# Query, key and value projections moved from a stage of their own into the attention tiles of a layer with a mixture of experts

## The chip, the cores and the metric

The program runs on one core of a Trainium2 chip. The metric is the device time of one execution in microseconds (us), lower is better. A profile of one further execution comes with it; its times count from the start of that execution's span. Engines are named as the profile names them: PE (TensorE matmuls), PEld (its weight loads), DVE (VectorE), ACT (ScalarE), POOL (GpSimd), SP (SyncE, which only issues DMAs here); a small q behind a name is that engine's queue.

## The reference, cut to what matters

```python
x = L0_attn_x                                   # 1 x 2048 x 256, float32
mod = silu(c) @ wmod                            # six vectors sa, ca, ga, sb, cb, gb
h = layernorm(x) * (1 + ca) + sa
q, k, v = split(h @ w_qkv.T)                    # 16 heads of 16
# window of 64: chunks of 64 queries look at the chunk before and their own, masked
attn = softmax(where(mask, q @ k.T / 4, -inf))
x = x + ga * ((attn @ v) @ w_out.T)
h = layernorm(x) * (1 + cb) + sb
# router: 4 of 16 experts a token by abs(u * silu(g)), softmax, bias
# every chosen expert: silu(h @ Wg.T) * (h @ Wu.T) @ Wd.T, times its weight; one shared expert
x = x + gb * (experts(h) + shared(h))
```

## The kernel before

Matmuls keep float32 accuracy by splitting an operand: ACT copies the high part (`hi`) in the matmul's format, DVE subtracts it from the source (`lo`), and the helper `three` (L109 is its matmul line) issues hi x hi, lo x hi and hi x lo for each of the two halves of the 256 columns. The program runs three stages, each a block of its own, and at the end of a block all engines wait for each other.

**Projection** (`project_qkv`). The 2048 rows are 16 tiles of 128 (64 rows of the first half of the sequence, 64 of the second) and 8 groups of two tiles. A group is loaded by SP, its moments and inverse deviation are made on DVE (`stats`: 16 short operations, the first L438, the last L123), ACT normalises it (L324), POOL multiplies and adds the modulation (`modulate`, L383 and L387), PE transposes it (L527, bank TH), ACT and DVE split it into `hT`, and POOL copies the last 64 columns of the group before in front of it (`carry_on`, L398), so that a chunk's keys lie beside those of the chunk before. PE then makes the queries (12 matmuls of 256 columns), the keys (12 of 384 columns, with the 64 carried) in banks QB, and the values tile by tile (24 of 256 columns, banks VB). ACT and DVE split queries and keys to `q_ev` and `k_ev`; SP stores them to DRAM (`q_scr`, `k_scr`). The loop over groups runs this 8 times. DVE makes constants and output weights in group 0 (`constants_and_out_weights`).

**Attention and routing** (`attention_and_routing`). For each tile n, queries and keys come back from DRAM (`load_queries`, `load_keys`) in another layout, and ACT spreads the queries over two halves (`spread`, L817, `Q2`). PE makes the scores of four heads at a time twice: as queries by keys (`scores`, L1179 mask, L1182, banks SB0 and SB1), of which DVE takes the row maximum (`row_max`, L938, 128x512), and turned as keys by queries (`scores_t`, L1192 and L1194, banks TB0 and TB1), of which ACT takes the exponential (`exps`, L823). The maximum must stand in the turned scores too: PE transposes it (`transpose_max`, L1210, into bank Y), ACT copies it (`max_out`, L783, `mT`), SP writes it by a DMA of one row into the mask operand `MM` (`put_max`), and the mask matmul of `scores_t` adds it. `weigh` (L1204, bank O) multiplies the probabilities with the values and a column of ones, DVE divides (`normalise`, L947 and L951), PE transposes (`transpose_o`, L1215) and projects (`project_out`, L109 into Y), DVE adds the residual (L966). Every second tile the second layernorm (`deviations`), the router, the choice of experts (`route_choice`, L1028 to L1040), ranks (L1242, L1243; `take_ranks`, L1049) and places are worked in, and POOL writes rows to the experts' places (`dispatch`, L144, indirect DMAs).

Each engine's order is the order in which its part of `tile(n, ...)` is written, and all waits are on counting semaphores. Scores of tile n+1 are made during tile n, the first two quarters of tile n+2 at its end. Raw weights of the first 8 experts are loaded in tiles 0 to 3.

**Experts and output** (`experts_and_output`): steps of 128 rows of one expert, then 16 tiles of the shared expert; it begins when the table of steps and the filler rows (`fill_up`, SP and ACT, L160) are there.

## Time and profile before

| | us |
|---|---|
| median of 3 runs | 646.9 |
| lowest and highest of them | 646.28, 657.03 |
| the profiled execution, its own time | 645.45 |
| its span in the trace | 643.6 |

The profiled execution lies 1.45 us below the median. 1.85 us of its time lie outside its span. Idle time of an engine matters only where the engine is what the others wait for.

### The profile page before, as it was taken

To read this page: it belongs to the slowest core of one execution; us is meant where nothing else is said; L and a number is where in the kernel's file an instruction comes from. 1 tells how busy PE (TensorE), PEld (TensorE's weight loads), DVE (VectorE), ACT (ScalarE), POOL (GpSimd) and SP (SyncE) were. 2 spreads that over 40 slices of the span, in tenths; PEclk is the share of its full clock that TensorE was granted. 3 is DMA by queue.
4 is the path that set the end of the run, shared out by engine and by line. 5 is a ranking of instruction groups with operands and counts; after the bars stand their busy time and mean duration, and the time that the engine had idled before them with its cause. 6 is when DMAs were issued, how large, how long until landed. Compare 5 with 4: busy or idle time off the path is not lost.

```text
span 643.6 us, 13294 instructions
## 1 busy us (share of the span) xinstructions
PE 522.1 (81%) x3587; PEld 491.1 (76%) x3588; DVE 403.6 (63%) x1154; ACT 278.1 (43%) x740; POOL 299.8 (47%) x337
## 2 busy tenths in 40 slices
PE   2497991899999878889963118699999999999796
PEld 1297891898989878789952017599998999999796
DVE  3687731336576747747677449957776677784643
ACT  1252443244545434433326327345555555563232
POOL 5644520200123525425375749934443444456894
PEclk9787996589999979985975559989999999999999
DMA  7135687449854726451347645324444444446941
GB/s 218 45 107 174 203 210 230 128 134 231 199 133 130 206 72 188 123 147 43 93 146 267 202 119 167 104 82 135 127 123 124 121 121 124 132 146 211 412 187 50
DMA packets 63668, 98.41 MB, mean 153 GB/s; under 512 B 10084, under 2 KB 48867, under 8 KB 62263
## 3 DMA queue, kind: packets, MB, share of 16 engines
q1 hardware_dynamic: 50504, 58.37, 33.7%
q0 software_dynamic: 9184, 32.66, 13.5%
q10 hardware_dynamic: 3918, 6.67, 3.3%
q8 instruction: 26, 0.43, 0.3%
q14 instruction: 36, 0.29, 0.1%
HBM read 60.84 MB, written 40.17 MB: 157 GB/s over the span
## 4 chain that ended last, share of the span: by engine, by line
PE 54%; DVE 10%; issue 7%; DMA 3%; ACT 2%; SPq 2%; another core or an unknown queue 2%; POOL 2%; ACTq 0%; DVEq 0%; POOLq 0%
PE GU L109 14%; PE YP L109 11%; PE O L1204 7%; PE SB L1182 3%; PE TB L1194 3%; PE HT L1728 3%; PE XT L1718 3%; PE SB L1179 2%; PE TB L1192 2%; PE Y L109 2%; DMA x_st<-xs_scr 1%; SPq L160 1%; PE X L109 1%; DMA MM<-mT 1%
## 5 line engine op out<-in xcount | busy, mean ns | idle before, releaser
L144 POOL DMA_INDIRECT xs_scr<-h,slot_u x64 | 62.5, 977 | 74.5 <-PE TB L1194 39.3
L1572 POOL DMA_INDIRECT ys_scr<-h,ids_st x60 | 62.0, 1034 | 72.3 <-DVE h L1626 69.0
L109 PE MATMUL GU<-gu_hi,xT 128*128 x320 | 85.3, 349 | 4.1 <-DVE lo L1655 3.2
L823 ACT ACTIVATE prob<-TB 128x512 f32<-128x512 f32 x64 | 38.2, 597 | 88.8 <-PE TB L1194 75.9
L1204 PE MATMUL O<-raw,prob 128*128 128x99 f32 x512 | 73.7, 296 | 0.0
L109 PE MATMUL YP<-dn_hi,aT 88*128 x320 | 68.9, 307 | 4.1 <-DVE aT L1611 4.0
L1618 DVE TENSOR_TENSOR h_act<-GU,g_act 128x176 f32<-128x176 f32 (+1 forms) x96 | 35.6, 370 | 55.3 <-ACT g_act L1490 29.4
L1204 PEld LDWEIGHTS O<-raw,prob 128*128 128x128 f32 x512 | 69.2, 212 | 0.0
L1497 ACT ACTIVATE aT<-HT 88x256 fp32r<-88x256 f32 (+1 forms) x96 | 38.2, 399 | 68.2 <-issue 36.7
L109 PEld LDWEIGHTS GU<-gu_hi,xT 128*128 128x128 f32 x320 | 53.2, 194 | 5.1 <-issue 5.1
L109 PEld LDWEIGHTS YP<-dn_hi,aT 88*128 88x128 f32 x320 | 48.9, 190 | 10.3 <-issue 6.3
L1718 PE MATMUL XT<-ident,x_st 128*128 128x128 f32 x192 | 37.9, 280 | 21.6 <-DMA x_st<-xs_scr 20.9
L938 DVE TENSOR_REDUCE neg_m<-SB 128x4 f32<-128x512 f32 x64 | 42.3, 687 | 17.5 <-PE SB L1182 17.0
L109 PE MATMUL GU<-lo,xT 128*128 x160 | 52.5, 328 | 0.0
L1490 ACT ACTIVATE g_act<-GU 128x176 f32<-128x176 f32 (+1 forms) x96 | 32.7, 341 | 45.2 <-PE GU L109 42.3
L1611 DVE TENSOR_TENSOR aT<-HT,aT 88x256 fp32r<-88x256 f32 (+1 forms) x96 | 42.4, 441 | 12.6 <-ACT aT L1497 5.2
L1182 PEld LDWEIGHTS SB<-dn_hi,gu_hi 97*128 97x128 f32 x256 | 45.1, 220 | 3.6
L1718 PEld LDWEIGHTS XT<-ident,x_st 128*128 128x128 f32 x192 | 26.7, 143 | 25.9 <-DMA x_st<-xs_scr 22.1
L109 PE MATMUL YP<-lo,aT 88*128 x160 | 45.3, 283 | 0.0
L1194 PEld LDWEIGHTS TB<-gu_hi,dn_hi 97*128 97x128 f32 x256 | 42.5, 208 | 3.2
L1179 PE MATMUL SB<-mask_key,mask_qry 126*128 126x512 f32 x64 | 33.5, 523 | 13.8 <-ACT gu_hi L817 13.6
L109 PE MATMUL QB<-gu_hi 128*128 128x256 f32 (+1 forms) x192 | 35.0, 346 | 10.2 <-DVE gu_hi L450 6.9
(226 smaller groups left out, 1291.3 us busy)
## 6 DMA issues: line engine op xcount, KB each, us to landing
x_st<-xs_scr SPq DMA_DIRECT2D x80, 144.0 KB
dn_hi<-k_scr SPq DMA_DIRECT2D x48, 192.0 KB, 6.8
planes<-ys_scr POOLq DMA_DIRECT2D x8, 1024.0 KB, 17.2
k_scr<-k_ev SPq DMA_DIRECT2D x8, 768.0 KB, 4.8
dn_hi<-q_scr SPq DMA_DIRECT2D x24, 256.0 KB, 4.3
q_scr<-q_ev SPq DMA_DIRECT2D x8, 512.0 KB, 3.0
raw<-in_egu SPq DMA_DIRECT2D x8, 352.0 KB
raw<-in_x SPq DMA_DIRECT2D x36, 64.0 KB, 2.7
```

What stands on the lines that cost most here:

```text
L109: mm = eng.matmul(out, a, b, start=(i + j == 0), stop=(i == len(pairs) - 1 and j == 2))
L144: eng.indirect_dma_start(T["xs_scr"], bass.IndirectOffsetOnAxis(ap=T["slot_u"][:, par, t % 2, k:k + 1], axis=0), T["h2"][:, row, :], None) ...
L823: eng.activation(prob[:, q, :], TB[q % 2][:, :], ACT.Exp, scale=SCALE).then_inc(exp_done, 1)
L938: eng.tensor_reduce(neg_m[:, p2, 4 * q:4 * q + 4], SB[q % 2][:, :].rearrange("p (h x) -> p h x", h=4), AX.X, ALU.max, negate=True).then_in ...
L1179: eng.matmul(bank[:, :].rearrange("p (h x) -> p h x", h=4), mask_qry[:, :], mask_key[0:MASKS, :].unsqueeze(1).broadcast_to([MASKS, 4, P]), ...
L1182: mm = eng.matmul(bank[:, hh * P:(hh + 1) * P], queries(t, 4 * q + hh), keys(par, 4 * q + hh, j), start=False, stop=True, skip_group_check ...
L1194: mm = eng.matmul(bank[:, hh * P:(hh + 1) * P], keys(par, 4 * q + hh, j), queries(t, 4 * q + hh), start=False, stop=True, skip_group_check ...
L1204: mm = eng.matmul(O[:, head // 8, at:at + WIDE * VC], prob[:, q, hh * P:(hh + 1) * P], VW[:, bass.ds(HEADS * n + head, WIDE), :].rearrange ...
L1497: eng.activation(aT[0:rows, p2, 0, 0:k, :], HT[p2][0:rows, 0:k * P].rearrange("p (k x) -> p k x", k=k), ACT.Copy).then_inc(aT_hi, 1)
L1572: eng.indirect_dma_start(ys, bass.IndirectOffsetOnAxis(ap=ids_st[:, r:r + 1].bitcast(U32), axis=0), results(r % 8), None).then_inc(sent[q] ...
L1611: eng.tensor_tensor(aT[0:rows, p2, 1, 0:k, :], HT[p2][0:rows, 0:k * P].rearrange("p (k x) -> p k x", k=k), aT[0:rows, p2, 0, 0:k, :].bitca ...
L1718: mm = eng.transpose(XT[t % 2][:, k * P:(k + 1) * P], x_st[:, t, k * P:(k + 1) * P], ident[:, :])
```

## The change

The projection stage and the attention stage become one block, `attend`. Only the keys and values of a group before the first one (needed as "the chunk before"), and groups 0 and 1, are projected ahead of tile 0 (`BEFORE`). Groups 2 to 7 are projected in tiles 0 to 11, half a group a tile, two tiles ahead of their use (`IN_TILE`): an even tile makes both halves of the queries and one of the keys, an odd tile the other half of the keys, the values, and the transposes of the next group. All of them go through one bank, Z, and each use waits until the one before has been split by ACT and DVE.

Keys are made for their own 256 columns, and POOL copies the 64 carried columns of the finished keys (`carry_keys`). Values are made once a group for odd tiles; the rows shifted by a chunk, which even tiles need, are copied within SBUF by two DMAs (`values_over`). The layernorm, its modulation and the loads of a group ride in the tiles too: `stats(e + 4)` at the end of odd tiles 1, 3, 5, 7 on DVE, `modulate_in` and `carry_keys` in even tiles on POOL behind the dispatches. Scores and turned scores share a ring of three banks (RB0 to RB2) in place of four, and a bank's next use waits for the row maximum or the exponential three places earlier. The maximum is no longer put into the mask operand: SP writes it as row 97 of the queries `Q2`, against a row of ones in the keys; its transpose uses a ring bank instead of Y. The experts loaded early are 6, in tiles 12 to 15, and 9 follow at the end of the attention instead of 7.

```diff
-FIRST = NE // 2
+FIRST = 6
...
+    first = [("T", -1), ("T", 0), ("K0", -1), ("K1", -1), ("Q0", 0), ("Q1", 0), ("K0", 0), ("K1", 0), ("V", -1), ("T", 1),
+             ("V", 0), ("Q0", 1), ("Q1", 1), ("K0", 1), ("K1", 1), ("V", 1), ("T", 2)]
+    each = []
+    for e in range(GROUPS - 2):
+        g = e + 2
+        each.append([("Q0", g), ("Q1", g), ("K0", g)])
+        each.append([("K1", g), ("V", g)] + ([("T", g + 1)] if g + 1 < GROUPS else []))
+    return first, each
...
+def score_place(n, q):
+
+    if n == 0:
+        return q
+    if n == 1 and q < 2:
+        return 4 + q
+    return 6 + 8 * (n - 2) + 6 + q if q < 2 else 6 + 8 * (n - 1) + 2 * q - 3
...
+def turned_place(n, q):
+
+    return 6 + 8 * n + (0, 2, 4, 5)[q]
...
-def project_qkv(nc, A, T, ctx, own):
+def attend(nc, A, T, ctx, own):
...
+    RB = [pb(f"RB{i}", [P, 512]) for i in range(3)]
     O = pb("O", [P, 2, 512])
+    X, Y, Z = pb("X", [P, 512]), pb("Y", [P, 512]), pb("Z", [P, 512])
+    SB, TB = RB[0:2], [RB[2], Z]
...
+        def store_keys(g):
+            eng.wait_ge(p_lo, split_by(USE[("K1", g)]))
+            eng.wait_ge(carried, g + 1)
...
+        def values_over(g):
+
+            eng.wait_ge(p_hi, USE[("V", g)] + 1)
...
+            eng.dma_start(Q2[n % 4][VALID + 1:VALID + 2].bitcast(F32).rearrange("o h c x -> o h (c x)"), mT[:, p2, :].bitcast(F32)).then_inc(mm_ld[p2], 16)
...
+            if not even and ahead:
+                store_keys(e + 2)
             if runs(n, 0, TILES - 2):
                 put_max(n + 1, (t + 1) % 2)
+            if even and ahead:
+                store_queries(e + 2)
+            if not even and ahead:
+                values_over(e + 2)
                 queries_in(e + 2)
...
         for n in range(2):
             for c in range(2):
+                spread(n, c)
+        take_hi("T", 2)
+        eng.wait_ge(wo_dve, KD)
...
+        def carry_keys(g):
+
+
+            eng.wait_ge(p_lo, split_by(USE[("K1", g - 1)]))
...
+            if t % 2 == 0 and e + 3 < GROUPS:
+                modulate_in(e + 3)
+            if t % 2 == 0 and e + 2 < GROUPS:
+                carry_keys(e + 2)
...
+        take_lo("T", 2)
+        eng.wait_ge(m_cp, 2)
...
+        stats(3)
+        eng.wait_ge(wo_hi, 1)
...
+            if in_tile(n, 2):
+                take_lo(*in_tile(n, 2))
+            if not even and e + 4 < GROUPS:
+                stats(e + 4)
...
+            if before is not None:
+                eng.wait_ge(p_hi, before + 1)
+                eng.wait_ge(p_lo, split_by(before))
...
+            at = (D if kind[0] == "K" else 0) + int(kind[1]) * P
+            cols = slice(at, at + P)
+            src = [[hT[:, u, hl, 2 * k:2 * k + 2, :].rearrange("p c x -> p (c x)") for hl in range(2)] for k in range(KD)]
+            three(eng, bank[:, 0:2 * P], [(w_hl[:, k, 0, cols], w_hl[:, k, 1, cols], *src[k]) for k in range(KD)]).then_inc(p_mm, 1)
...
+            if i in SCORES:
+                n, q = SCORES[i]
+                eng.wait_ge(s_red, 4 * n + q + 1)
+                if q == 3:
+                    eng.wait_ge(mt_cp, n + 1)
+            else:
+                n, q = TURNED[i]
+                eng.wait_ge(exp_done, 4 * n + q + 1)
...
+            scores_t(n, 0)
             if more:
-                if not even and runs(n, 3):
-                    eng.wait_ge(keys_ld[1], LD * e)
-                scores(n1, t1, 2)
-            scores_t(n, t, 1)
+                scores(n + 1, 2)
+            if in_tile(n, 0):
+                project(*in_tile(n, 0))
+            scores_t(n, 1)
...
-                if runs(n, 1):
-                    eng.wait_ge(oT_lo, m + 1)
-                else:
-                    eng.wait_ge(mt_cp, n + 1)
-                transpose_max(n1, (t + 1) % 2)
+                transpose_max(n + 1)
             weigh(n, 1)
             if runs(n, 1):
-                if more:
-                    eng.wait_ge(mt_cp, n + 2)
                 project_out(m)
```

On PE, tile 7 (an odd tile in the middle) from its first turned scores to its third. L1192/L1194 are turned scores, L1179/L1182 scores, L1215 the transpose of the output, L1204 `weigh`. Before:

```order
L1192 MATMUL TB0<-MM_1,mask_key 128x512
L1194 MATMUL TB0<-gu_hi,dn_hi 128x128 x4
L1179 MATMUL SB0<-mask_key,mask_qry 128x512
L1182 MATMUL SB0<-dn_hi,gu_hi 128x128 x4
L1192 MATMUL TB1<-MM_1,mask_key 128x512
L1194 MATMUL TB1<-gu_hi,dn_hi 128x128 x4
L1179 MATMUL SB1<-mask_key,mask_qry 128x512
L1182 MATMUL SB1<-dn_hi,gu_hi 128x128 x4
L1215 MATMUL Y<-ident,o_n 128x128 x2
L1204 MATMUL O<-raw,prob 128x99 x4
L1192 MATMUL TB0<-MM_1,mask_key 128x512
```

The same place now (turned scores L1268/L1271, scores L1255/L1258, transpose L1302, `weigh` L1289):

```order
L1268 MATMUL RB2<-mask_qry,mask_key 128x512
L1271 MATMUL RB2<-gu_hi,dn_hi 128x128 x4
L1255 MATMUL RB0<-mask_key,mask_qry 128x512
L1258 MATMUL RB0<-dn_hi,gu_hi 128x128 x4
L111 MATMUL Z<-dn_hi,gu_hi 128x256 x6
L1268 MATMUL RB1<-mask_qry,mask_key 128x512
L1271 MATMUL RB1<-gu_hi,dn_hi 128x128 x4
L1255 MATMUL RB2<-mask_key,mask_qry 128x512
L1258 MATMUL RB2<-dn_hi,gu_hi 128x128 x4
L1302 MATMUL Y<-ident,o_n 128x128 x2
L1289 MATMUL O<-raw,prob 128x99 x4
L111 MATMUL Z<-gu_hi,dn_hi 128x256 x12
```

Six matmuls of keys have come in behind the first scores, twelve of values behind the first `weigh`, and the banks follow the ring.

On DVE, the turn from tile 7 to tile 8: L966 adds the residual, L976/L977 are moments, L1049 takes the ranks, L947/L951 normalise tile 7's output, L938 are the row maxima of tile 9. Before:

```order
L966 TENSOR_TENSOR raw<-Y,x_res 128x256
L976 BN_STATS ln2_st<-raw 128x6
L977 BN_AGGR ln2_mv<-ln2_st 128x2
L1049 TENSOR_TENSOR rank_f<-X,iota_e 128x32
L947 RECIPROCAL rden<-O 128x16
L951 TENSOR_TENSOR o_n<-O,rden 64x256 x2
L938 TENSOR_REDUCE neg_m<-SB0 128x4
L938 TENSOR_REDUCE neg_m<-SB1 128x4
```

The same place now (residual L913, moments L923/L924, ranks L996), cut where the last rows of `stats` begin to repeat:

```order
L913 TENSOR_TENSOR raw<-Y,x_res 128x256
L923 BN_STATS ln2_st<-raw 128x6
L924 BN_AGGR ln2_mv<-ln2_st 128x2
L996 TENSOR_TENSOR rank_f<-X,iota_e 128x32
L869 TENSOR_TENSOR dn_hi<-Z,dn_hi 128x2x4x64
L854 BN_STATS ln_st<-raw 128x6 x2
L857 BN_AGGR ln_mv<-ln_st 128x2 x2
L118 TENSOR_SCALAR ln_nw<-ln_mv 128x2
L119 TENSOR_SCALAR ln_nw<-ln_nw 128x2
L121 SCALAR_TENSOR_TENSOR ln_nw<-ln_nw 128x2
L122 TENSOR_TENSOR ln_nw<-ln_nw 128x2
L124 SCALAR_TENSOR_TENSOR ln_nw<-ln_nw 128x2
```

The split of the next group's transposes (L869) and the 16 operations of `stats` (L854 to L125, seven more behind the last row shown) now stand between the ranks and the normalisation of tile 7's output (L894), behind which the row maxima of tile 9 (L885) come.

On SP, tile 7, the DMAs of the key, the maximum, the queries and the outputs. Before (L138 keys in, L705 residual rows in, L713 `put_max`, L130 queries in, L721 and L728 rows out):

```order
L138 DMA dn_hi<-k_scr 32x1536 x3
L705 DMA x_res<-in_x 64x256 x2
L713 DMA gu_hi<-mT 1x16x128
L130 DMA dn_hi<-q_scr 32x2x1024 x3
L721 DMA x1_scr<-raw 64x256 x2
L728 DMA h2_scr<-h2 64x2x256 x2
```

Now (L472 residual rows in, L428 `store_keys`, L478 `put_max`, L463 and L465 `values_over`, L188 queries in, L485 and L492 rows out):

```order
L472 DMA x_res<-in_x 64x256 x2
L428 DMA k_scr<-raw 128x8x192
L478 DMA gu_hi<-mT 1x16x128
L463 DMA raw<-raw 64x528
L465 DMA raw<-raw 64x528
L188 DMA raw<-q_scr 32x2x1024 x3
L485 DMA x1_scr<-raw 64x256 x2
L492 DMA h2_scr<-h2 64x2x256 x2
```

The store of the keys, which waits for POOL's `carry_keys`, has come in front of `put_max`, and all six loads of keys now stand at the start of the next tile.

## Rows read from the trace of the kernel before

**Rows 1.** The page: its first line, and busy time of each engine.

```profile
span 643.6 us, 13294 instructions
...
PE 522.1 (81%) x3587; PEld 491.1 (76%) x3588; DVE 403.6 (63%) x1154; ACT 278.1 (43%) x740; POOL 299.8 (47%) x337
```

**Rows 2.** Busy time by stretch: length, PE PEld DVE ACT POOL, PEclk, DMA, GB/s.

```profile
30.50:98.00 67.50, 60.53 (x412) 59.27 (x412) 45.56 (x156) 28.31 (x69) 28.40 (x21) 0.90 0.59 175
98.00:121.60 23.60, 8.28 (x31) 7.32 (x31) 6.50 (x12) 6.97 (x11) 4.33 (x8) 0.57 0.77 222
...
135.70:275.40 139.70, 127.58 (x978) 121.13 (x977) 92.44 (x288) 63.60 (x111) 45.96 (x71) 0.96 0.60 160
275.40:329.30 53.90, 48.93 (x332) 46.73 (x332) 35.35 (x116) 18.69 (x37) 24.08 (x34) 0.84 0.29 85
```

**Rows 3.** PE in order of time: start, length, line, out<-in, idle time before.

```profile
30.50 6.54 PE L109 MATMUL QB<-gu_hi 128*128 128x256 f32 x24 [3.27 <-POOL gu_hi L398]
...
73.14 0.60 PE L527 MATMUL TH<-ident,raw 128*128 128x128 f32 x4
73.49 3.11 PE L109 MATMUL VB<-gu_hi 128*128 128x256 f32 x24
...
94.93 3.02 PE L109 MATMUL VB<-gu_hi 128*128 128x256 f32 x24
...
111.60 0.80 PE L1179 MATMUL SB<-mask_key,mask_qry 126*128 126x512 f32 x1 [13.64 <-ACT gu_hi L817]
...
121.63 0.80 PE L1192 MATMUL TB<-gu_hi,mask_key 127*128 127x512 f32 x1 [0.97 <-DMA gu_hi<-mT]
```

**Rows 4.** DVE in order of time: one `stats`, then modulation vectors and gates.

```profile
24.87 0.74 DVE L438 BATCH_NORM_STATS2 ln_st<-raw 128x6 f32<-128x256 f32 x2
...
28.16 0.16 DVE L123 SCALAR_TENSOR_TENSOR ln_nm<-ln_mv,ln_rs 128x2 f32<-128x2 f32 x1
...
29.24 0.41 DVE L464 TENSOR_SCALAR mod<-VB 128x256 f32<-128x256 f32 x1
...
33.25 0.64 DVE L474 SCALAR_TENSOR_TENSOR gb<-g_tmp 128x256 f32<-128x256 f32 x1
```

**Rows 5.** Waits of PE, 118 to 330: total, times, longest.

```profile
PE Y L109 <- ACT mT L783: 8.0, 6, 2.2
PE Y L1210 <- issue: 3.5, 3, 1.2
...
PE Y L109 <- issue: 1.4, 2, 0.8
...
PE Y L1210 <- DVE oT L956: 0.9, 1, 0.9
```

**Rows 6.** Waits of ACT, the same stretch.

```profile
ACT prob L823 <- remote: 12.7, 5, 2.8
```

**Rows 7.** DVE in order of time: the turn to tile 8, and one later operation.

```profile
214.33 0.42 DVE L966 TENSOR_TENSOR raw<-Y,x_res 128x256 f32<-128x256 f32 x1 [0.25 <-PE Y L109]
...
218.42 1.29 DVE L938 TENSOR_REDUCE neg_m<-SB 128x4 f32<-128x512 f32 x2
...
244.19 1.26 DVE L1039 TENSOR_TENSOR msum<-msum,mask_e 128x16 fp32r<-128x16 f32 x1
```

**Rows 8.** POOL in order of time, beside the last of rows 7.

```profile
244.12 1.30 POOL L672 TENSOR_TENSOR h<-h2t,mod 128x512 f32<-128x512 f32 x1 [0.74 <-DMA xs_scr<-h,slot_u]
```

**Rows 9.** The chain that ended last: start, length, what; two `put_max`.

```profile
118.53 3.05 DMA gu_hi<-mT
...
151.72 5.55 DMA MM<-mT
```

**Rows 10.** Busy time by stretch, as rows 2: two stretches at the lower clock.

```profile
227.80:234.60 6.80, 6.66 (x29) 6.47 (x30) 1.33 (x5) 1.84 (x4) 0.00 (x0) 0.50 0.09 21
...
285.80:302.90 17.10, 17.10 (x76) 16.42 (x76) 10.97 (x38) 6.09 (x11) 6.67 (x7) 0.50 0.17 51
```

**Rows 11.** PE, in front of the second of them: start, length, idle time before.

```profile
284.58 0.97 PE L109 MATMUL Y<-gu_hi,oT 128*128 128x256 f32 x6 [2.22 <-ACT mT L783]
```

More of the change, by code:

```diff
@@ L8 @@
+import math
 from contextlib import ExitStack
@@ L842, in tile @@
                 router_exp(e - 2, 0)
-            if ahead and even:
-                spread(n + 2, (t + 2) % 4, 0, e + 1)
+            if in_tile(n, 1):
+                take_hi(*in_tile(n, 1))
+            if ahead:
+                spread(n + 2, 0 if even else 1)
             if not even and runs(n, 3):
@@ L1115, in tile @@
                 row_max(n + 1, p2, 1)
-            if even and n >= 6:
-                place(e - 3)
+            if even and n >= 4:
+                h2_lo(e - 2)
+            if more:
+                row_max(n + 1, p2, 2)
+            if in_tile(n, 0):
+                take_lo(*in_tile(n, 0))
             if not even and n >= 3:
@@ L1128, in tile @@
                 o_lo(m)
+            if even and n >= 6:
+                place(e - 3)
+            if in_tile(n, 1):
+                take_lo(*in_tile(n, 1))
             if even and n >= 4:
@@ L1166, in _, with modulation @@
     def _(eng):
-        def keys(par, head, j):
-            return K2[par][:, head, CH * j:CH * (j + 2)]
-        def queries(t, head):
-            return Q2[t][:, head].rearrange("p c x -> p (c x)")
-        def scores(n, t, q):
-            j, par = t % 2, t // 2
-            if runs(n, 1) or q >= 2:
-                eng.wait_ge(s_red, 4 * n + q - 1)
-            bank = SB[q % 2]
+        def modulation(b, bank):
+            for k in range(KD):
+                mm = eng.matmul(bank[:, :], c_col[:, k, :], wmod[:, k, 2 * D * b:2 * D * (b + 1)], start=(k == 0),
+                                stop=(k == KD - 1))
+            mm.then_inc(mod_mm, 1)
@@ new lines, in keys, with queries, freed @@
+        def keys(n, head, rows):
+            return K2[n // 2 % 2][0:rows, head, CH * (n % 2):CH * (n % 2 + 2)]
+        def queries(n, head, rows):
+            return Q2[n % 4][0:rows, head].rearrange("p c x -> p (c x)")
+        def freed(i):
+            while i >= 0 and i not in SCORES and i not in TURNED:
+                i -= 3
+            if i < 0:
+                return
+            if i in SCORES:
[3 more added lines that the diff above has]
+                    eng.wait_ge(mt_cp, n + 1)
+            else:
+                n, q = TURNED[i]
+                eng.wait_ge(exp_done, 4 * n + q + 1)
@@ L1193, in scores_t @@
             for hh in range(4):
[L1194 removed]
+                mm = eng.matmul(bank[:, hh * P:(hh + 1) * P], keys(n, 4 * q + hh, VALID + 2), queries(n, 4 * q + hh, VALID + 2),
                                 start=False, stop=True, skip_group_check=True)
```

933 lines of the change are left out of this document (469 added, 464 removed).

## The prediction

> **What bounds the kernel now.** I read the page first: PE is busy 81% of the span, ahead of DVE with 63% [rows 1]. An average hides stages, so the stretches come next. In the projection stage PE is busy 60.53 of 67.50 us, in tiles 1 to 11 it is busy 127.58 of 139.70, in the last tiles 48.93 of 53.90; DVE has 92.44 of 139.70 [rows 2]. PE is the limit in both stages, and work given to it there costs its full time, while DVE has about a third free. Between the stages lie 23.60 us in which PE works only 8.28: the last split and store of keys, the end of a block, the way back from DRAM, the spread, the first scores, the maximum [rows 2]. PE in order of time shows the hole: 13.64 us idle before the first scores at 111.60, and the first turned matmul of tile 0 at 121.63 [rows 3]. From there the 16 tiles run to 329.3. What follows (choice of experts, fillers, experts, output) has the same instructions before and after except that 9 experts instead of 7 are loaded at the end of the attention; I leave it as it is. So two questions decide: when does tile 0 start, and how long do 16 tiles take.
>
> **Tile 0 starts earlier: -47.6 us.** Before: 121.63. Now only groups -1, 0 and 1 are projected first: 12 matmuls of 256 columns each for keys -1, 0 and 1, for queries 0 and 1 and for values -1, 0 and 1, that is 96 in all. The first 24 took 6.54 us at the low clock, later ones 3.11 for 24 [rows 3], so they need 6.5 + 9.3 = 15.9 us of PE. PE began at 30.50 after waiting 3.27 for POOL's `carry_on` [rows 3], which goes; from 29, with some 4 us for the transposes and for the 17 uses of Z that follow each other's splits, they end at about 49. Behind them DVE has a queue before it may take the first row maximum: the split of T(2), which stands behind four spreads on ACT (to about 55), modulation vectors and gates 4.65, `stats(3)` 3.45 [rows 4], output weights and router parts, which I estimate at 3.8 from the same kind of rows. That makes 67. Then four row maxima of some 1.3 each [rows 7] with the transpose and copy behind them, partly under one another, about 4, and one `put_max` of 3.05 [rows 9]: 74. Bounds: 68 if PE's scores and DVE's constants lie beside one another better, 84 if the splits and the first loads come in series.
>
> **Projections inside the tiles: +30.0.** Six groups are made there, each 24 matmuls for queries and keys, 12 for values and four transposes (one group fewer): 36 x 0.130 + 0.35, about 5.0 [0.130 is 3.11 / 24, rows 3]. The transposes' 0.35 is the distance between the starts at 73.14 and 73.49 [rows 3]. PE is 91% busy in tiles, so nothing hides this: it goes into a tile as its own length, unless it fills a wait, which is the next term.
>
> **Waits of PE that it fills: -10.** `project_out` waited for the maximum's copy in six odd-to-even turns, 8.0 in sum, since transpose and output shared Y; with the waits of the transpose itself, 3.5, 1.4 and 0.9, these are 13.8 us [rows 5]. The transpose now goes through a ring bank, and its readers are further away. I keep 3.8, since ACT has its own late waits at five turned quarters, 12.7 us with a longest of 2.8 [rows 6], and with PE no longer late elsewhere, `weigh` will meet some of those. Bounds 5 and 13.8.
>
> **`stats` at the end of odd tiles: +9.8.** Its 16 operations are 3.45 us of DVE [rows 4]. In the turn they stand with the split of T behind the ranks and in front of the normalisation and of the row maxima of two tiles ahead; a row maximum frees a bank of the ring, and with three banks PE has one spare place only. Before, DVE went from the residual at 214.33 to those maxima at 218.42 with little slack [rows 7]. `stats` is there four times, in tiles 1, 3, 5 and 7. In 5 and 7 I take 3.2 (3.45 with a little cover), in 1 and 3, with fewer things queued, half: 2 x 3.2 + 2 x 1.7 = 9.8. Bounds: 0, if values (12 matmuls, 1.55 us) and the output's series cover it, and 16, with the split of T, about 0.5 each, on top.
>
> **`put_max` in odd tiles: +5.** On SP it now stands behind `store_keys`, which waits for DVE's split and for POOL's `carry_keys`; and on ACT the spread and `normalise_x1` come between. `carry_keys` stands behind dispatches and modulation on POOL. Who waits: ACT's exponentials for the mask product, and then `weigh`. The DMA itself takes 3.05 to 5.55 us [rows 9] and had been started nearly a tile ahead. Bounds 0 (it still lands in time) and 16 (2.7 in each of six tiles, the difference of its two lengths and a little); I take 5, nearer to zero, because of all the transfers of the maximum behind tile 0's only this one, at 151.72, stands in the chain that ended last [rows 9]: they had slack elsewhere.
>
> **POOL beside DVE: +2.** POOL gets three more operations of about 1.3 us a pair of tiles [like rows 8]. In rows 7 an operation of DVE on 128x16 took 1.26 us that started just after one of POOL of 1.30 [rows 8]; operations as small otherwise take about 0.16 [rows 4]. Six pairs, a third of them meeting DVE at a bad place: 6 x 1/3 x 1.1, about 2. The Trainium skill ("SBUF — State Buffer", "Who interferes with whom") says that DVE and GpSimd share a port that one holds for the whole of an instruction; the row agrees. By that rule alone, were each of the 18 operations to hold DVE up on PE's path, the term would be 18 x 1.1, about 20 in place of 2.
>
> **Clock: -2.4.** Two stretches of 6.8 and 17.1 us ran at half the full clock, 1.2 GHz, PE full throughout [rows 10]; in front of the second PE had waited 2.22 for the maximum's copy [rows 11], and a wait of the same kind preceded the first. Half of 23.9, 11.9 us, is what these stretches lost. The wait that preceded them goes. Against it: the start of tile 0 has the low clock for a while as before it (the page shows 0.57 in 98 to 121.60 [rows 2]), +2.5, and the waits for `stats` are of the length that came before the fall of the clock: I set +7, one stretch of the mean size of the two, and a little. The bounds are -11.9 and, four stretches like the longer, +34 - 11.9, which is the last rival below.
>
> **Sum.** -47.6 + 30.0 - 10 + 9.8 + 5 + 2 - 2.4 = -13.2. Against the profiled execution, 645.45, that is 632.2, **632**. It lies 1.45 below the median; a median after would be nearer 633 if this repeats, within my rounding. A cross-check by PE's busy time: keys of 256 instead of 384 columns save 8 x 12 x 0.065 = 6.2, values once a group save 8 x 12 x 0.130 = 12.5, group -1 costs 3.1: 15.6 less work, with the idle time at the front about as long (all of 13.64 goes, but DVE's queue before tile 0 stands in its place). The two ways give 13 and 16.
>
> **The rivals.**
>
> A, the forecast, **632**, own range 622 to 642, from the bounds of the small terms taken together and not all at one end. Chance 0.50.
>
> B, **all is covered**: the three banks suffice, `stats` lies beside the values and the output's series, `put_max` lands in time, the clock stays up. Then -47.6 + 30.0 - 13.8 - 11.9 + 2.5 + 4.9 (half the term of `stats`) + 2 (POOL) on 645.45: 612. For it speaks that DVE has a third of the time free [rows 2]; against it that its free time doesn't lie at the turns [rows 7]. Chance 0.16.
>
> C, **the start is late**: the projection's splits go one after the other through Z, each use waiting for ACT and DVE, and the DVE queue starts later; first turned matmul at 84 in place of 74. Or, at the same price, `put_max` waits for `carry_keys` each odd tile (16 instead of 5). 642 to 643: no change that can be told. That the change doesn't do what it says (projections don't fill idle time but only add to the tiles) is in this case too: the gap of 23.6 and the waits that go are given back by 30 in the tiles. Chance 0.20.
>
> D, **slower**: the waits for `stats` and the split of T at the odd-to-even turns are as long as the 2.22 us that came before the 17.1 us stretch [rows 11], and each time the clock falls to 1.2 GHz for as long. Price: 17.1 / 2, 8.5 us at each of four turns, 34, in place of the 7 in my sum: 632 + 27 = 659. Slower than before it is from about three such turns on. For it: PE was stopped 2.2 us and the clock fell; against it: of six waits at those turns, 8.0 in sum, only the longest two were followed by such a stretch [rows 5, 10]. Chance 0.12; the last 0.02 is for anything else. The Trainium skill ("TensorE: Matmul & The Clock Gate", "HAM oscillation — how this bites in real kernels") warns of just this pattern, bursts of matmuls with waits in between that throttle PE again; the trace agrees in the two stretches and not in the four shorter waits.
>
> **Range and chances.** 613 to 655 leaves out the tail of B and half of D. A measurement of this kernel can tell about 2% from no change, some 13 us, so the border for faster is 632.5 to 634: my forecast lies on it. Faster: all of B and somewhat over half of A, 0.48. Slower, over 658 to 660: half of D and its tail, 0.10. Within 2%: 0.42.
>
> **What would show it.** In the changed kernel's profile the first turned scores stand at 74 (68 to 84), with PE waiting before them for the DMA of the maximum and, a step further back, DVE full from 50 on. PE's waits for the maximum's copy are gone from `project_out`; in their place, after tiles 5 and 7, PE waits before scores (L1255) for the row maximum L885, 3 us each. A pair of tiles with projection is 5 us longer in PE's work than one without, and the tiles take 16 x 13 + 30 or so, some 240 in place of 208. Values of a group are 12 matmuls. The stretch from 285.8 at half clock is gone. I am wrong if the waits before `scores_t` (the mask row) sum to over 10, which is `put_max`; if tile 0 starts beyond 84; or if the granted clock in the tiles falls below 0.9 on the mean, which is D.

## The result and the profile after

The changed kernel took 666.5 us in the median of 10 runs (662.62 to 672.99), the kernel before 652.0 (646.28 to 658.04); ratio 1.0255, 95% interval 1.0208 to 1.0301. It is slower, and outside the predicted range of 613 to 655. The profiled execution took 669.12 us, 23.7 more than that of before. (The ratios compare undisturbed runs of both kernels only, so a ratio can differ by 1% or so from the quotient of two medians.)

The page's first line and its busy times, to set against [rows 1]:

```profile
span 667.3 us, 12927 instructions
PE 533.1 (80%) x3517; PEld 500.7 (75%) x3518; DVE 389.7 (58%) x1147; ACT 272.5 (41%) x729; POOL 295.5 (44%) x339
```

PE has 70 matmuls fewer and is nevertheless busy 11 us longer: it worked at a lower clock for longer. The table by stretch says where (length, busy time of PE, PEld, DVE, ACT, POOL, the granted clock, DMA). The first row is the time from the last projection to tile 0, then tiles 0, 2, 3, 7, 8, 10, 11 and 13, then two sums (tiles 0 to 10 and 11 to 15, the last `weigh` included) and the rest:

```profile
48.80:70.83 22.03, 8.54 (x33) 7.42 (x32) 12.33 (x41) 5.10 (x7) 0.00 (x0) 0.59 0.90 218
70.83:84.76 13.93, 13.93 (x92) 13.37 (x92) 3.73 (x8) 6.39 (x12) 1.04 (x1) 0.79 0.16 49
...
97.48:117.27 19.79, 16.59 (x101) 15.90 (x101) 9.09 (x27) 7.01 (x13) 1.33 (x2) 0.74 0.62 151
117.27:130.44 13.17, 13.17 (x109) 12.71 (x109) 8.52 (x31) 7.42 (x14) 4.35 (x4) 1.00 0.34 94
...
185.64:207.40 21.76, 17.80 (x114) 17.15 (x113) 12.32 (x49) 8.91 (x18) 8.01 (x12) 0.76 0.26 76
207.40:233.68 26.28, 21.25 (x113) 20.27 (x113) 10.81 (x36) 7.39 (x16) 8.65 (x12) 0.68 0.60 165
...
250.60:264.87 14.27, 13.70 (x113) 13.18 (x113) 7.29 (x21) 5.90 (x12) 5.89 (x9) 1.00 0.96 253
264.87:288.98 24.11, 17.94 (x110) 17.15 (x109) 11.80 (x45) 7.56 (x15) 7.24 (x13) 0.72 0.28 86
...
300.31:322.70 22.39, 17.01 (x91) 16.07 (x91) 11.72 (x43) 6.41 (x11) 8.95 (x16) 0.70 0.40 116
...
70.83:264.87 194.04, 174.76 (x1177) 167.62 (x1178) 102.90 (x340) 77.52 (x148) 54.01 (x73) 0.83 0.50 135
264.87:352.40 87.53, 70.22 (x439) 67.09 (x439) 45.84 (x162) 26.26 (x51) 33.13 (x53) 0.75 0.45 129
352.40:667.00 314.60, 254.45 (x1750) 239.57 (x1748) 204.68 (x514) 148.39 (x493) 178.74 (x186) 0.90 0.50 159
```

Tile 0 begins at 70.83, 50.8 us earlier than in [rows 3], and what follows the tiles takes about what it took before: 314.6 us for its 1750 matmuls, and 313.7 then. The tiles took 329.3 - 121.6 = 207.7 us before and take 352.4 - 70.8 = 281.6 now: the whole loss is there. A tile with projection and without trouble takes 13 to 14 us at full clock, like 117.27 and 250.60; eight tiles take 18 to 26. There are two kinds of trouble. PE in order of time, one of the first kind (tile 2) and two of the second (tiles 7 and 11), all of them waiting with scores for a bank whose last user is DVE's row maximum:

```profile
101.53 0.80 PE L1255 MATMUL RB<-mask_key,mask_qry 126*128 126x512 f32 x1 [3.19 <-DVE neg_m L885]
...
190.45 0.80 PE L1255 MATMUL RB<-mask_key,mask_qry 126*128 126x512 f32 x1 [3.96 <-DVE neg_m L885]
...
271.73 0.80 PE L1255 MATMUL RB<-mask_key,mask_qry 126*128 126x512 f32 x1 [5.96 <-DVE neg_m L885]
```

The first kind comes in tiles 2, 4, 6 and 8 (3.19, 2.55, 3.09, 2.86, together 11.7 us): DVE does `stats` first, as forecast. DVE in front of the wait of tile 2, its first and last operation of `stats`, then the normalisation and the row maxima:

```profile
95.85 0.74 DVE L854 BATCH_NORM_STATS2 ln_st<-raw 128x6 f32<-128x256 f32 x2
...
99.14 0.16 DVE L125 SCALAR_TENSOR_TENSOR ln_nm<-ln_mv,ln_rs 128x2 f32<-128x2 f32 x1
99.58 0.26 DVE L894 RECIPROCAL rden<-O 128x16 f32<-128x16 f32 x1 [0.28 <-issue]
...
100.78 1.29 DVE L885 TENSOR_REDUCE neg_m<-RB 128x4 f32<-128x512 f32 x2
```

The second kind comes in tiles 7, 11, 13 and 15 and late in tile 8, also where there is no `stats` any more. DVE in front of the wait of tile 7:

```profile
181.65 0.18 DVE L924 BATCH_NORM_AGGREGATE ln_mv<-ln_st 128x2 f32<-128x6 f32 x1
185.97 0.42 DVE L877 TENSOR_TENSOR raw<-Z,raw 128x256 fp32r<-128x256 f32 x1 [4.13 <-issue]
188.50 0.26 DVE L894 RECIPROCAL rden<-O 128x16 f32<-128x16 f32 x1 [2.11 <-remote]
```

DVE is idle here. It waits for PE: `normalise` (L894) wants the last `weigh`. ACT waits as well, and PE's own rows (first fence, then ACT's) say that the work was done long before:

```profile
181.04 0.92 PE L111 MATMUL Z<-dn_hi,gu_hi 128*128 128x256 f32 x6
...
183.33 1.13 PE L1289 MATMUL O<-raw,prob 128*128 128x99 f32 x8 [0.50 <-ACT prob L655]
```

```profile
185.55 0.38 ACT L606 ACTIVATE raw<-Z 128x256 fp32r<-128x256 f32 x1 [2.27 <-remote]
```

The matmuls into Z end at 181.96 and ACT, which has nothing else to do since 183.28, reads Z at 185.55; the last `weigh` ends at 184.46 and DVE starts on it at 188.50. So completions of PE are taken up by the other engines about 4 us late; in tile 11, where a `weigh` that ended at 263.69 was taken up at 269.78, 6 us. What runs beside it is POOL:

```profile
176.89 1.10 POOL L202 DMA_INDIRECT xs_scr<-h,slot_u  x1 [13.99 <-DVE slot_u L1010]
...
185.94 0.96 POOL L202 DMA_INDIRECT xs_scr<-h,slot_u  x1 [0.30 <-issue]
187.11 1.26 POOL L781 TENSOR_TENSOR raw<-raw,mod 128x512 f32<-128x512 f32 x1 [0.21 <-issue]
```

All eight indirect DMAs of a pair of tiles run here in one series of 10 us, which ends at 186.90, and the last of the late completions is taken up 1.6 us behind that. Before, they ran in two series of four, 4.8 us each, 5.9 to 11.6 us apart (4.3 in the last pair); the exponential that waited "remote" [rows 6] started 0.9 us behind such a series. Two edits bear on the series, and neither is in the part of the diff that stands above nor in a term of my sum. `place`, which makes the slots, moved down in DVE's even tiles, and POOL's wait between the halves names an earlier quarter:

```diff
                 row_max(n + 1, p2, 1)
-            if even and n >= 6:
-                place(e - 3)
...
                 o_lo(m)
+            if even and n >= 6:
+                place(e - 3)
...
                 dispatch(e - 3, 0)
-                eng.wait_ge(st_mm, 4 * n + 5)
+                eng.wait_ge(st_mm, 4 * n + 2)
                 dispatch(e - 3, 1)
```

### The profile page after: what moved, and what is told of

Same layout as the page of the kernel before. It is cut to its first block, busy times and chain, and to the rows that moved or that the text cites. A ratio compares the mean times of both kernels' runs of the same rounds, so it can differ in the third digit from the quotient of the medians.

```text
span 667.3 us, 12927 instructions
## 1 busy us (share of the span) xinstructions
PE 533.1 (80%) x3517; PEld 500.7 (75%) x3518; DVE 389.7 (58%) x1147; ACT 272.5 (41%) x729; POOL 295.5 (44%) x339
## 4 chain that ended last, share of the span: by engine, by line
PE 57%; issue 13%; DVE 13%; DMA 6%; ACT 3%; SPq 3%; another core or an unknown queue 2%; ACTq 1%; POOL 1%; DVEq 0%; POOLq 0%
PE GU L111 13%; PE YP L111 10%; PE O L1289 7%; PE Z L111 5%; PE RB L1271 3%; PE RB L1258 3%; PE HT L1816 3%; PE RB L1255 3%; PE XT L1806 3%; PE RB L1268 2%; DMA planes<-ys_scr 2%; PE Y L111 2%; SPq L218 2%; PE X L111 2%
## 5 line engine op out<-in xcount | busy, mean ns | idle before, releaser
L1289 PE MATMUL O<-raw,prob 128*128 128x99 f32 x512 | 76.8, 303 | 6.5 <-issue 5.8
L1289 PEld LDWEIGHTS O<-raw,prob 128*128 128x128 f32 x512 | 72.2, 219 | 7.6 <-issue 6.5
L655 ACT ACTIVATE prob<-RB 128x512 f32<-128x512 f32 x64 | 37.9, 591 | 71.9 <-PE RB L1271 42.4
L1255 PE MATMUL RB<-mask_key,mask_qry 126*128 126x512 f32 x64 | 37.2, 581 | 37.1 <-DVE neg_m L885 32.6
L885 DVE TENSOR_REDUCE neg_m<-RB 128x4 f32<-128x512 f32 x64 | 42.6, 688 | 25.8 <-PE RB L1258 23.0
L1258 PEld LDWEIGHTS RB<-dn_hi,gu_hi 97*128 97x128 f32 x256 | 50.4, 244 | 4.1
L781 POOL TENSOR_TENSOR raw<-raw,mod 128x512 f32<-128x512 f32 x9 | 11.5, 1275 | 93.9 <-ACT raw L578 90.0
L1271 PEld LDWEIGHTS RB<-gu_hi,dn_hi 98*128 98x128 f32 x256 | 47.2, 230 | 3.7
L1258 PE MATMUL RB<-dn_hi,gu_hi 97*128 97x128 f32 x256 | 45.0, 309 | 0.0
```

What stands on the lines that cost most here:

```text
L655: eng.activation(prob[:, q, :], RB[turned_place(n, q) % 3][:, :], ACT.Exp, scale=SCALE).then_inc(exp_done, 1)
L885: eng.tensor_reduce(neg_m[:, p2, 4 * q:4 * q + 4], RB[score_place(n, q) % 3][:, :].rearrange("p (h x) -> p h x", h=4), AX.X, ALU.max, nega ...
L1255: eng.matmul(bank[:, :].rearrange("p (h x) -> p h x", h=4), mask_qry[:, :], mask_key[:, :].unsqueeze(1).broadcast_to([MASKS, 4, P]), start ...
L1258: mm = eng.matmul(bank[:, hh * P:(hh + 1) * P], queries(n, 4 * q + hh, VALID + 1), keys(n, 4 * q + hh, VALID + 1), start=False, stop=True, ...
L1271: mm = eng.matmul(bank[:, hh * P:(hh + 1) * P], keys(n, 4 * q + hh, VALID + 2), queries(n, 4 * q + hh, VALID + 2), start=False, stop=True, ...
L1289: mm = eng.matmul(O[:, head // 8, at:at + WIDE * VC], prob[:, q, hh * P:(hh + 1) * P], VW[:, HEADS * n + head:HEADS * n + head + WIDE, :]. ...
```

## The experiments

Their names: `place` early or late is its place in the kernel before or in the changed one; "split" is the dispatch in two series.

### e1 to e4: one cause at a time, both together, and one in the kernel before

e1_place_early moves `place` back. e2_stats_mid moves `stats`:

```diff
                 row_max(n + 1, p2, 2)
             if in_tile(n, 0):
                 take_lo(*in_tile(n, 0))
+            if even and runs(e, 1) and e + 3 < GROUPS:
+                stats(e + 3)
...
-            if not even and e + 4 < GROUPS:
-                stats(e + 4)
```

> The changed kernel with one step of DVE put back: `place` (the slots of a pair of tiles, on which POOL's `dispatch` waits) stands in even tiles behind the second row maximum again, as in the kernel before, and not behind `o_lo`. Theory A: in the changed kernel `place` comes so late that both halves of the dispatch run in one series of eight indirect DMAs (10 us, from 176.89, 221.88, 258.17, 295.82 and 329.55), completions of PE behind the series come late, and DVE's normalisation and row maxima, on which the ring of three banks waits, with them; PE idles 4.0, 2.5, 6.5, 5.4 and 5.8 us in tiles 7, 9, 11, 13 and 15, and runs at 1.2 GHz after each. Then the series are of four again, those waits shrink to under 1.5 us each, tiles 7 to 15 get 25 to 40 us shorter and the kernel takes 627 to 642. Theory B, the prediction's own: the `stats` at the end of odd tiles are what costs; then tiles 9, 11, 13 and 15 change little and the time stays above 655.

> The changed kernel with `stats(e + 4)` taken from the end of odd tiles 1, 3, 5, 7 and put into the middle of even tiles 2, 4, 6, 8 (behind the third row maximum and the first split of Z), where DVE waits for PE. Theory A (late series of dispatches is the larger part): the waits of PE at 101.53, 133.84, 166.00 and 211.11 (3.19, 2.55, 3.09, 2.86 us, 11.7 in sum) go, and with them the stretches at the lower clock behind them; tiles 2, 4, 6 and 8 get 15 to 25 us shorter, tiles 11, 13 and 15 stay as they are (24.1, 22.4, 24.4 us); total 642 to 652. Theory B (`stats` at the turn is the whole cause): total below 635. Theory C (DVE has no free time in the middle either): the wait moves to the fourth row maximum or the output's split and the time stays within 5 us of the changed kernel.

> Both edits at once: `place` early and `stats` in the middle of even tiles. If the two causes are separate and are all that costs, their gains add: 605 to 625, PE's waits between tile 0 and the last below 12 us in sum (38 us idle in the changed kernel) and a mean clock above 0.9 in tiles 1 to 15. If the ring of three banks itself is too short (theory C), PE still waits before scores for DVE's row maximum at most turns, 1 to 3 us each, and the time stays above 635.

> The kernel before with the one step moved as the change moves it: `place` behind `o_lo` in even tiles. Nothing else is changed, four banks and the projection stage stay. Theory A: the two halves of the dispatch run together as eight; with four banks and little else at the turn PE's idle time grows, and its clock falls after it: +8 to +25 us (654 to 670). If the place of `place` matters only together with the ring of three banks: within 5 us of the kernel before.

| | median us | ratio to before, 95% | span of the profile |
|---|---|---|---|
| e1_place_early | 654.5 | 1.013 (0.976 to 1.050) | 649.9 |
| e2_stats_mid | 643.1 | 0.995 (0.990 to 0.999) | 640.7 |
| e3_both | 640.8 | 0.993 (0.987 to 1.000) | 638.2 |
| e4_before_place_late | 658.7 | 1.023 (1.008 to 1.038) | 650.7 |

e2's time is what theory A said, at its lower end. By stretch, its tiles 2, 3, 7 and 9:

```profile
96.18:109.75 13.57, 12.45 (x101) 11.86 (x101) 9.09 (x31) 7.13 (x13) 1.33 (x2) 1.00 0.96 236
109.75:122.93 13.18, 13.18 (x110) 12.72 (x109) 8.41 (x27) 7.42 (x14) 4.33 (x4) 1.00 0.30 87
163.67:188.72 25.05, 17.72 (x113) 17.06 (x113) 11.97 (x45) 7.52 (x14) 11.48 (x17) 0.73 0.32 98
202.17:228.95 26.78, 18.28 (x114) 17.62 (x113) 11.97 (x45) 7.54 (x14) 11.37 (x17) 0.68 0.31 92
```

Tile 2 falls from 19.8 to 13.6 us at full clock. The stretches didn't come quite as expected: the four even tiles are 33.5 us shorter in sum and not 15 to 25, and tiles 7 and 9 are 13 us longer than in the changed kernel. The even tile is over sooner, and more of the series of eight (159.31 to 169.30 here) now lies behind the turn at 163.67. e1 and e3 missed: e1 was expected at 627 to 642 and e3 at 605 to 625. `place` early did not break the series: the wait 4n+2 alone makes it, and `place` sets its hour. In both it still had eight DMAs (156.69 to 166.68 in e3) and only started earlier in the even tile, since the wait 4n+2 no longer held the second half back. The trouble moved with it from the odd tiles into the even ones (e3, tiles 3, 6 and 8):

```profile
113.40:126.58 13.18, 13.18 (x110) 12.72 (x109) 8.41 (x27) 7.42 (x14) 4.33 (x4) 1.00 0.32 88
153.85:175.08 21.23, 17.20 (x113) 16.19 (x113) 12.21 (x42) 7.34 (x16) 11.30 (x14) 0.82 0.75 213
191.38:210.48 19.10, 15.62 (x113) 14.89 (x113) 11.52 (x41) 7.27 (x16) 9.78 (x12) 0.91 0.78 221
```

That fits a cause in the series, and not one in `place` alone. In e4 the wait 4n+5 is still there, and the late `place` leaves 1.9 us between the two fours; it is some 2% slower already, within theory A's 654 to 670. Theory C (no free time in the middle, ring too short) falls with e2.

### e5, e6 and e8: the series broken up

e5_split is e3 with POOL's even tile in another order; e6_paced gives each of the eight DMAs a later quarter to wait for; e8_only_wait is the changed kernel with e5's order alone:

```diff
             elif n >= 6:
                 dispatch(e - 3, 0)
-                eng.wait_ge(st_mm, 4 * n + 2)
-                dispatch(e - 3, 1)
             if t % 2 == 0 and e + 3 < GROUPS:
                 modulate_in(e + 3)
             if t % 2 == 0 and e + 2 < GROUPS:
                 carry_keys(e + 2)
+            if t % 2 == 0 and n >= 6:
+                eng.wait_ge(st_mm, 4 * n + 5)
+                dispatch(e - 3, 1)
```

> The kernel of e3 (place early, stats in the middle) with POOL's part of an even tile put in another order: first half of the dispatch, `modulate_in`, `carry_keys`, then the wait for the turned scores 4n+5 (the first of the next tile, as in the kernel before, not 4n+2), then the second half. In e3 the wait 4n+2 was fulfilled when the first half ended, so eight indirect DMAs ran as one series of 10 us all the same, and completions of PE came up to 7 us late until 1.8 us behind its end. Theory A (a series of eight is the cause, not `place` as such): series of four with a gap, PE's waits in tiles 6, 8, 10, 12, 14 (19 to 21 us each instead of 13.5) shrink to under 1.5 us each; total 605 to 622. Theory D (any eight indirect DMAs in a pair of tiles cost the same, in one series or two): total within 6 us of e3.

> As e5, but each of the eight indirect DMAs of a pair waits for a later quarter of the turned scores (4n+1, +2, +3, then `modulate_in` and `carry_keys`, then +4, +5, +5, +6, +6), so that no more than two run in a row where POOL isn't behind. Theory A, if only the length of a series counts: no late completion of PE anywhere, total at or up to 6 us below e5. Theory D: the same time as e3. A second way in which it may fail: POOL is late with the modulation of the second layernorm, which stands behind the last of the eight, and the router's matmuls wait for it.

> The changed kernel, with nothing but POOL's order and wait of e5 (second half of the dispatch behind `modulate_in` and `carry_keys` and the wait 4n+5); `place` stays late and `stats` at the turn. Theory A: the first half begins at the middle of the even tile as in the changed kernel (176.89 in tile 6), the second not before the next tile's first turned scores; series of four, so the waits of tiles 7, 9, 11, 13 (4.0, 2.5, 6.5, 5.4 us) go and those of tiles 2, 4, 6, 8 (11.7 us in sum) stay: 635 to 648. If `place` early is needed too: the two halves still run with a gap of less than 2 us and the time stays above 655.

| | median us | ratio to before, 95% | span of the profile |
|---|---|---|---|
| e5_split | 611.0 | 0.932 (0.916 to 0.948) | 611.6 |
| e6_paced | 614.9 | 0.944 (0.933 to 0.955) | 613.3 |
| e8_only_wait | 642.4 | 0.986 (0.974 to 0.999) | 641.0 |

e5 and e8 lie where theory A put them; theory D (eight cost the same however they are spread) falls, since e5 has the same eight DMAs a pair as e3, starts them at the same time (156.28) and is 26.6 us shorter in the span. e6 missed by a little: it was to be at or below e5. It didn't space the DMAs as meant either (five still ran in a row, 169.09 to 175.21), so it can't tell what shorter series would give. The tiles of e5 that answer to those of e3 (6, 7 and 8), and tile 10:

```profile
153.46:168.22 14.76, 14.12 (x113) 13.26 (x113) 11.45 (x41) 7.22 (x16) 5.48 (x8) 1.00 0.88 248
168.22:183.66 15.44, 14.02 (x114) 13.19 (x113) 10.92 (x43) 7.43 (x14) 10.09 (x16) 1.00 0.46 134
183.66:197.97 14.31, 13.87 (x113) 13.21 (x113) 11.50 (x41) 7.14 (x16) 5.54 (x8) 1.00 0.88 246
215.65:234.79 19.14, 19.14 (x112) 18.57 (x113) 8.60 (x24) 6.14 (x13) 4.58 (x5) 0.68 0.60 162
```

A series of four isn't free: tile 4, with as many matmuls and no dispatch, takes 13.46 us in e5. No long wait is left, and only tile 10 and the end of tile 9 ran at the lower clock. In e8 the waits of `stats` stay (longest 3.2 us), tiles 7, 9 and 11 take 15.4, 15.4 and 14.8 us in place of 21.8, 16.9 and 24.1, and tile 13 (19.7) is still long. There the first four ended only at 279.96, when tile 13 had begun at 279.64; in tiles 7, 9 and 11 they ended 1.8 to 3.9 us ahead of the tile.

### e9 to e11: each part put back alone

> The kernel of e5 (611 us) with `stats(e + 4)` put back to the end of odd tiles 1, 3, 5, 7, as the change has it; `place` early and the dispatch in two series of four stay. What it costs beyond e5 is the price of `stats` at the turn alone. Theory A: PE waits for the row maximum at four turns, some 3 us each (11.7 in sum in the changed kernel), and runs at 1.2 GHz for 8 to 14 us behind each: together 6 to 8 us a turn, 25 to 32 in sum, so 633 to 645. Theory B', the prediction's size (9.8 for the waits and 7 for the clock): 625 to 630.

> The kernel of e5 with `place` alone put back behind `o_lo`. Its cost beyond e5 is the price of the late slots while the dispatch still runs in two series of four. Theory A (the length of the series is what costs, not its hour): within 8 us of e5, 605 to 620. Theory E (the first series then falls into the turn to the odd tile, where the ring of banks waits for DVE's normalisation and row maxima): PE waits of 2 to 4 us in odd tiles and 620 to 635.

> The kernel before with `place` late (as e4) and also the wait in front of the second half of the dispatch changed from the turned scores 4n+5 to 4n+2, as the change has it: eight indirect DMAs in a row, four banks, nothing else. e4 alone gave a ratio of 1.02 with two series of four almost touching. Theory A: the same late completions as in the changed kernel, in a kernel that has neither the ring nor the projections; PE idles 3 to 6 us in odd tiles 7, 9, 11, 13, 15 and falls to 1.2 GHz: +20 to +45 us. If the four banks give enough slack: within 5 us of e4.

| | median us | ratio to before, 95% | span of the profile |
|---|---|---|---|
| e9_stats_turn | 636.3 | 0.974 (0.965 to 0.984) | 637.5 |
| e10_place_late | 619.8 | 0.949 (0.941 to 0.958) | 623.9 |
| e11_before_eight | 663.7 | 1.016 (1.007 to 1.026) | 663.0 |

e9 prices `stats` at the turn: 637.5 - 611.6 = 25.9 us of span, as theory A had it (633 to 645). Its tiles 2, 4, 6 and 8:

```profile
99.50:117.23 17.73, 14.53 (x101) 13.88 (x101) 9.05 (x27) 6.90 (x13) 1.33 (x2) 0.81 0.70 168
130.40:151.42 21.02, 18.47 (x113) 17.88 (x113) 10.77 (x33) 7.38 (x16) 1.29 (x1) 0.76 0.65 165
165.28:186.80 21.52, 18.43 (x113) 17.83 (x113) 11.85 (x39) 7.34 (x16) 5.87 (x8) 0.76 0.68 176
201.74:223.89 22.15, 19.30 (x114) 18.60 (x113) 11.66 (x38) 7.39 (x16) 5.96 (x8) 0.69 0.62 162
```

Against e5's 13.58, 13.46, 14.76 and 14.31 they are 4.2, 7.6, 6.8 and 7.8 us longer, 26.3 in sum. PE's busy time grew by 2.1, 5.0, 4.3 and 5.4 of that, 16.8, with the same matmuls: the lower clock. The other 9.5 are idle time. e10 prices the late `place` at 12.3 us of span, and by its median lies at the border of the two theories. The series are of four, yet tiles 7 and 9 take 21.1 and 20.7 us again. POOL and DVE around the turn to tile 7, which begins at 166.73 (the last DMA of the first four, the first of the second four, then DVE's normalisation):

```profile
166.37 0.96 POOL L202 DMA_INDIRECT xs_scr<-h,slot_u  x1 [0.30 <-issue]
...
170.69 1.02 POOL L202 DMA_INDIRECT xs_scr<-h,slot_u  x1 [0.16 <-issue]
```

```profile
168.84 0.26 DVE L894 RECIPROCAL rden<-O 128x16 f32<-128x16 f32 x1 [3.90 <-remote]
```

The `weigh` ended at 165.55 and DVE took it up at 168.84, 1.5 us behind the first four (162.39 to 167.33) and before the second four began at 170.69. So the first four alone did this harm, by lying over the turn, and the 3.4 us between the two halves have no part in it: that is theory E. (In e4 it is the same: taken up at 209.14, the second four from 210.12.) In e4, e8 and e10 every odd tile that began up to 0.6 us before the first four had ended took 15.3 to 21.1 us (e4's four, e10's 7, 9 and 13, e8's 13); those that began 1.8 us or more behind their end took 14.6 to 15.4, one of them with 3.5 us between the halves (e8's 11). The length of a series counts (e3 against e5), and its hour too.

e11 has the series of eight in the kernel with four banks and the old projection. Its odd tile 7, with the clean tile ahead of it:

```profile
199.72:211.16 11.44, 11.44 (x96) 11.06 (x95) 6.42 (x19) 5.37 (x11) 3.56 (x4) 1.00 0.50 139
211.16:230.73 19.57, 16.71 (x91) 15.97 (x91) 12.83 (x43) 6.18 (x11) 9.18 (x16) 0.65 0.57 153
```

Tiles 7, 9, 11 and 13 take 19.4 to 20.0 us each, for 18.1, 18.3, 15.3 and 19.4 in e4, but the whole costs 1.6% (some 11 us) and not 20 to 45: tiles 8 and 12, which ran at 0.80 and 0.81 of full clock for 16.8 us each in the kernel before, are clean now. The ring of three banks is thus not needed for the damage. In its tile 7 DVE took up the `weigh` at 212.59, in the middle of the series (206.69 to 216.70) and 1.0 us behind its fourth DMA: a late completion need not wait for the end of all eight.

### e12 and e13: the way into tile 0

```diff
+        eng.memset(msum[:, 0, 0, :].bitcast(F32), 0.0).then_inc(first, 1)
+        for q in range(4):
+            row_max(0, 0, q)
         stats(3)
...
+        take_hi("T", 2)
         for n in range(2):
             for c in range(2):
                 spread(n, c)
-        take_hi("T", 2)
```

e13_front_max is this and, on SP:

```diff
         store_keys(1)
+        put_max(0, 0)
         keys_in(1)
         values_over(1)
         queries_in(1)
-        put_max(0, 0)
```

> The kernel of e5 with two orders changed ahead of tile 0: ACT splits T(2) before the four spreads, and DVE takes tile 0's four row maxima before `stats(3)`, the low part of the output weights and three fills (some 4.5 us). In e5 and the changed kernel the scores are there from 54 us and DVE takes the first maximum at 62.5. Theory A (DVE's queue is what tile 0 waits for, as the prediction had it): first turned scores at 62 to 65 in place of 70.6, total 6 to 8 us below e5, 602 to 606. Rival: the time is given back, because tiles 0 and 1 run at the lower clock for as long, or `put_max` then collides with the first loads: within 3 us of e5.

> The kernel of e12 with SP's `put_max(0, 0)` in front of the second group's `keys_in`, `values_over` and `queries_in`. In e12 DVE and PE were done with tile 0's maximum some 4 us earlier, but tile 0 began at 69.88 and not at 62 to 65: SP issued the maximum at 63.17 behind eleven loads, and it took 6.6 us on busy queues (PE waited 8.02 for it). If that queue is what holds tile 0 now: SP issues it at about 60, it lands in 3 to 4 us, tile 0 starts at 63 to 65, and the kernel is 4 to 6 us faster than e12 and e5 (ratio 0.922 to 0.928). Rival: the loads behind it land later and tile 1 or 2 waits for keys, or tiles 0 and 1 run at the lower clock for as long as they start earlier: ratio 0.932 or above.

e12 took 612.3 us (ratio 0.934, 0.923 to 0.946), no better than e5: its rival was right. The transpose of the maximum ran at 58.98 (65.57 in the changed kernel), and then PE waited for the maximum's DMA, which SP issued behind eleven others:

```profile
63.17 0.61 SPq L478 DMA_DIRECT2D gu_hi<-mT  x1
```

```profile
69.88 0.76 PE L1268 MATMUL RB<-mask_qry,mask_key 126*128 126x512 f32 x1 [8.02 <-DMA gu_hi<-mT]
```

In e13 SP issues it first and tile 0 starts at 62.30:

```profile
60.30 0.61 SPq L478 DMA_DIRECT2D gu_hi<-mT  x1
```

e13's span is 597.4 us and its median 603.5 (599.21 to 607.75, 8 runs), the lowest of all; its ratio is 0.940 (0.933 to 0.948). The expected ratio, 0.922 to 0.928, was missed, and the ratio doesn't part e13 from e5 and e12. Of the 14.2 us between the spans of e13 and e5, 8.3 are the start of tile 0; some 7 are e5's slow stretch in tiles 9 and 10, which e13 did not have and which doesn't hang on the edit as far as I can tell. That e13 beats the kernel before is shown. Against e5 only the earlier start of tile 0 is shown, by the trace; a gain in the whole time is not.

## Why the prediction was wrong

**Start of tile 0, -47.6: right.** 70.83 for a forecast of 74, -50.8, with PE waiting 2.4 us for the DMA of the maximum. Also right in its cause, DVE's queue, as the changed kernel goes; e12 shows that the DMA of the maximum stood only just behind it, which the prediction did not see.

**Projections +30.0 and waits filled -10: right.** At full clock tiles 4 and 5 are 13.45 and 13.83 us in e2 [e2's trace], and were 11.9 each before: 3.5 a pair, six pairs, 21 for a forecast of 20. No wait for the maximum's copy is left.

**`stats` +9.8: right as idle time, wrong in what follows.** e9 shows 9.5 us more idle time than e5 in the four tiles. Somewhat lucky: the waits themselves are 11.7 in sum, and those of tiles 1 and 3, put at 1.7 each, were 3.2 and 2.55. Each wait was followed by a fall to 1.2 GHz, 16.8 us more, for which the sum had +7. I had argued that of six waits in the kernel before only the longest two were followed by such a stretch, and took one in four; here 2.55 to 3.2 us of waiting was followed by one each time. This is the mis-sized term: 26 in place of 9.8 + 7 = 16.8. The Trainium skill describes this pattern, bursts with waits between them that throttle PE again ("TensorE: Matmul & The Clock Gate", "HAM oscillation — how this bites in real kernels"); here the trace agrees at all four turns. Rival D had the mechanism, and I gave it 0.12; its price for the lower clock, 8.5 a turn, was above the measured 2.1 to 5.4, and that its 659 lies near the result is luck, since it had nothing for the dispatch either.

**`put_max` +5 and POOL beside DVE +2: nothing seen in the time.** In the tiles PE never waits for the maximum's DMA or before `scores_t`, but for 0.6 us. An operation of DVE on 128x16 took 1.18 us at 157.45, beside one of POOL of 1.27, but tile 5 took its 13.82 us all the same. Nor is there room for the 20 us of the estimate that let every such meeting fall on PE's path, by the port that the Trainium skill says the two engines share ("SBUF — State Buffer", "Who interferes with whom").

**Clock, the rest of it: open.** The two slow stretches before, -11.9, were to go. In e5 another of some 7 us stands in tiles 9 and 10, and in e13 none.

**The missing term, about +30.** The sum had nothing for the dispatch. I wrote that late exponentials [rows 6] would meet `weigh` and kept 3.8 us for them, without asking what made them late. The spans give the size twice: e2 less e5 is 29.1 us (both without `stats` at the turn), the changed kernel less e9 is 29.8. That these two agree also says that the two causes add; single spans scatter by some us, the medians give 32.1 and 30.2. The forecast with both put right, 632.2 + 9 + 30 = 671, is within 2 us of what was measured (669.1 profiled). Part of that is luck: 7 us for `put_max` and POOL weren't spent and tile 0 began 3 us sooner, while e5, on which both sizes rest, has its slow stretch of 7. The step that failed is the inventory of the change, which put the dispatch at nothing without a reason: POOL's dispatches kept their lines and their count, but what spaced them, `place` and the wait between the halves, was changed.

**What is argued, not shown:** that the lower clock follows from the waits. It fits the tiles above, and both go and come together in e2, e5 and e9, but no run held the wait and changed only the clock. And a wait isn't all of it: in e5 PE waited 1.32 us at 209.31 and ran at 1.2 GHz from 212 to 225; in e13 it waited 1.32 us at the same place, 202.00, and kept the full clock. e5 from 212, then e13 from 202:

```profile
212.00:225.00 13.00, 13.00 (x57) 12.42 (x57) 5.63 (x12) 2.17 (x4) 6.32 (x13) 0.50 0.99 247
...
202.00:215.00 13.00, 13.00 (x108) 12.70 (x109) 6.90 (x18) 4.23 (x11) 8.82 (x16) 1.00 0.87 224
```

Left open is why completions of PE come late while POOL issues indirect DMAs. That the series is the cause is shown by moving it (e1, e3) and breaking it up (e5, e8), and e10 shows that a series of four over a turn is enough; by what path it holds PE's signals back is not shown.

## What to carry to other kernels

Read the diff for waits whose number changes and for steps that only move, above all on an engine that "has time": what they space out, and over what they then lie, may matter more than what they do. When a wait in the profile is put down to "remote" though the engine named by the code had long been done, look at what every other engine did in the microseconds before; that was in the kernel before for anyone to see. And price a new wait of PE of 2.5 us or more at two to three times its length if the matmuls around it run without a break: here 9.5 us of waiting cost 26.
